# First attention layer: queries projected on token rows and normed there, scores two quarters behind

## The diff under test

Only the first attention layer takes the new paths. A quarter now projects one tile of 128 tokens for all four heads, with tokens on the partitions (the operands of the matmul are swapped). ScalarE squares the tile, VectorE sums it by head and scales, GpSimd takes the power, VectorE multiplies the tile by it, and TensorE turns it in four transposes one quarter later; ScalarE copies it out, and the scores of a tile are made two quarters behind its projection. The norm sums on TensorE are gone; scaling and mask become one VectorE instruction; the exponential moves from the second to the third quarter of a slot. The rounding of the query weights goes from GpSimd to ScalarE, by blocks of rows instead of heads, and their remainders stand before the split of V in GpSimd's stream.

```diff
         @block.gpsimd
+            def rest_wq(g, r):
+                pool.wait_ge(s["wq_hi"], g * KC + r + 1)
+                nc.gpsimd.tensor_tensor(wq_lo[:, r, :, :], wq_raw[:, r, :, :], wq_hi[:, r, :, :].bitcast(F32),
+                                        ALU.subtract).then_inc(s["wq_lo"], 1)
+
+            def reciprocal_norm(m, t):
+                pool.wait_ge(s["rvar"], m * TPS + t + 1)
+                nc.gpsimd.tensor_tensor(rr[:, :], rv[:, :], c.neghalf[:, 0:GROUP], ALU.pow).then_inc(s["rinv"], 1)
...
             def slot(g, j, new, soft, old):
                 m = g * SLOTS + j
+                if rms and new:
+                    for t in range(3):
+                        reciprocal_norm(m, t)
                 if soft:
-                    if rms:
-                        pool.wait_ge(s["rvar"], m)
-                        nc.gpsimd.tensor_tensor(rr[:, :], rv[:, :], c.neghalf[:, :], ALU.pow).then_inc(s["rinv"], 1)
                     pool.wait_ge(s["rcp"], m)
                     half = prob[:, (j - 1) % 2, :, :]
                     nc.gpsimd.tensor_tensor(half, half, over_keys(rc[:, :]), ALU.mult).then_inc(s["prob"], 1)
+                if rms and new:
+                    reciprocal_norm(m, 3)
+                    if isinstance(g, int) and m == 0:
+                        norm(3)
+                if rms and j == SLOTS - 1 and not isinstance(g, int):
+                    for r in range(KC):
+                        rest_wq(g + 1, r)
+                if soft:
                     split_v(m - 1, j - 1)
...
         @block.tensor
+            def project_tokens(m, g, j, t):
...
+                pe.wait_ge(s["q"], at("q", m * TPS + t - 1))
+                at_ = P * (TPS * (j % SLOTS) + t)
+                for r in range(KC):
+                    if j % SLOTS == 0 and t == 0:
+                        pe.wait_ge(s["wq_lo"], (g + j // SLOTS) * KC + r + 1)
+                    for i, (w, x) in enumerate(((wq_hi, xt_hi), (wq_lo, xt_hi), (wq_hi, xt_lo))):
+                        mm = nc.tensor.matmul(q_ps[t % 2][:, :, :].rearrange("p a q -> p (a q)"), x[:, r, at_:at_ + P],
+                                              w[:, r, :, :].rearrange("p h m -> p (h m)"),
+                                              start=r == 0 and i == 0, stop=r == KC - 1 and i == 2)
...
+            def turn_queries(tile, t):
+                pe.wait_ge(s["qn"], tile + 1)
+                for h in range(GROUP):
+                    tr = nc.tensor.transpose(q_ps[t % 2][:, 2 * h:2 * h + 2, :].rearrange("p b q -> p (b q)"), qn[:, h, :],
+                                             c.ident[:, :])
+                tr.then_inc(s["qt"], 1)
+
+            def scores_of_tile(m, j, tile, t):
+
+                pe.wait_ge(s["q"], at("q", tile + 1))
+                if t == 0:
+                    pe.wait_ge(s[f"k_in{j % 2}"], (m - j % 2) * 8 + 16)
+                    pe.wait_ge(scores_out, m + scores_lead)
+                for hp in range(2):
+                    for b in range(2):
+                        mm = nc.tensor.matmul(sc_ps[:, 4 * t + 2 * hp + b, :],
...
-                    if rms:
-                        nc.tensor.matmul(rs_ps[:, i:i + 1], columns(sq), ones[:, :], start=True, stop=True)
...
+            def slot_of_tokens(g, j, new, soft, old):
+                m = g * SLOTS + j
+                for t in range(TPS):
+                    if old:
+                        values(m - 2, j - 2, t)
+                    if new:
+                        project_tokens(m, g, j, t)
+                        for x in tiles_after(m, t):
+                            turn(x)
+                    tile = turned_at(m, t, new, soft)
+                    if tile is not None:
+                        turn_queries(tile, (t - 1) % TPS)
+                    if old and t < TPS - 1:
+                        transpose(m - 2, j - 2, t + 1)
+                    if soft and t == TPS - 1:
+                        transpose(m - 1, j - 1, 0)
+                    tile = scored_at(m, t, new, soft)
+                    if tile is not None:
+                        scores_of_tile(m - (t < 2), j - (t < 2), tile, (t - 2) % TPS)
+                    if old:
+                        output(m - 2, g, j - 2, t, [None] * GROUP)
...
         @block.scalar
+            def squares(m, t):
+                act.wait_ge(s["qmm"], m * TPS + t + 1)
+                act.wait_ge(s["ssum"], at("ssum", m * TPS + t))
+                nc.scalar.activation(sq[:, :, :].rearrange("p h m -> p (h m)"), q_ps[t % 2][:, :, :].rearrange("p a q -> p (a q)"),
+                                     ACT.Square).then_inc(s["sq"], 1)
...
+                    if j == SLOTS - 1 and t == TPS - 1 and not isinstance(g, int):
+                        act.wait_ge(s["wq_in"], (g + 1) * 16 + 16)
+                        for r in range(KC):
+                            if r < KC - 1:
+                                act.wait_ge(s["wq_free"], g * (KC - 1) + r + 1)
+                            else:
+                                act.wait_ge(s["qmm"], m * TPS + t + 1)
+                            wq_rounded(g + 1, r)
+                    if new:
+                        squares(m, t)
...
         @block.vector
+            def mean_squares(m, t):
+                dve.wait_ge(s["sq"], m * TPS + t + 1)
+                nc.vector.reduce_sum(rv[:, :], sq[:, :, :], AX.X).then_inc(s["ssum"], 1)
+                dve.wait_ge(s["ssum"], at("ssum", m * TPS + t + 1))
+                nc.vector.tensor_scalar(rv[:, :], rv[:, :], 1.0 / HD, EPS, ALU.mult, ALU.add).then_inc(s["rvar"], 1)
+
+            def scaled_queries(m, t):
+                dve.wait_ge(s["rinv"], m * TPS + t + 1)
+                dve.wait_ge(s["qt"], at("qt", m * TPS + t))
+                nc.vector.tensor_tensor(qn[:, :, :], q_ps[t % 2][:, :, :].rearrange("p a q -> p (a q)")
+                                        .rearrange("p (h m) -> p h m", h=GROUP),
+                                        rr[:, :].unsqueeze(2).to_broadcast([P, GROUP, HD]), ALU.mult).then_inc(s["qn"], 1)
```

More of the change, by code:

```diff
@@ L445, in stage_attention @@
         s = c.names(f"at{n}", "wq_in wo_in k_in0 k_in1 v_in row_in ones wq_hi wq_lo wo_hi wo_lo v_hi v_lo qmm q sq sc "
-                              "rvar rinv raw masked max shift exp sum rcp prob tr pthi ptlo pv othi otlo wo xacc "
+                              "wq_free ssum qn qt rvar rinv raw max shift exp sum rcp prob tr pthi ptlo pv othi otlo wo xacc "
                               "stats mean_var veps rstd xln ln_tr xt_hi xt_lo bo_in bo")
-        LEAD = {"q": 2, "sq": 2, "sc": 1, "raw": 1, "shift": 1, "ptlo": 2, "pv": 8, "otlo": 1, "wo": 2, "xacc": 1,
+        LEAD = {"q": 2, "ssum": 1, "qt": 1, "sc": 1, "raw": 1, "shift": 1, "ptlo": 2, "pv": 8, "otlo": 1, "wo": 2, "xacc": 1,
                 "xt_lo": 3}
@@ L466, in stage_attention @@
         if rms:
-            sq = sb("sq", [P, TPS * 2, GROUP, S])
-            rv, rr = sb("rv", [P, CMB]), sb("rr", [P, CMB])
+            sq, qn = sb("sq", [P, GROUP, HD]), sb("qn", [P, GROUP, HD])
+            rv, rr = sb("rv", [P, GROUP]), sb("rr", [P, GROUP])
             mask = sb("mask", [P, S])
-            ones = sb("ones", [P, 1])
         else:
@@ L479, in stage_attention @@
         pt_ps = pb("pt", [P, 512])
-        rs_ps = pt_ps[:, 256:256 + CMB]
         pv_ps = pb("pv", [P, 2, 512])
@@ L492, in turned, with turned_at, scored_at @@
             return (pv_ps[:, 0, :], pv_ps[:, 1, :], wo_ps[:, :])[t % 3].rearrange("p (k m) -> p k m", k=KC)
-        queries_out, scores_out = s["sq" if rms else "q"], s["raw" if rms else "shift"]
-        queries_lead, scores_lead = LEAD["q"], LEAD["raw"]
+        scores_out = s["raw" if rms else "shift"]
+        scores_lead = LEAD["raw"]
+        def turned_at(m, t, new, soft):
+            if t == 0:
+                return m * TPS - 1 if soft else None
+            return m * TPS + t - 1 if new else None
+        def scored_at(m, t, new, soft):
+            return (m * TPS + t - 2) if (soft if t < 2 else new) else None
         def tiles_after(m, h):
@@ L612, in slot @@
                     add_bias(3)
-                if j == SLOTS - 1 and not isinstance(g, int):
+                if not rms and j == SLOTS - 1 and not isinstance(g, int):
                     c.wait_alone("pool", pool, s["wq_in"], (g + 1) * 16 + 16)
@@ L632, in add_bias @@
                     nc.gpsimd.tensor_tensor(c.X[:, t, :], c.X[:, t, :], bo[:, :], ALU.add).then_inc(s["bo"], 1)
+            norm(0)
             if rms:
[L635 to L641, removed]
+                for r in range(KC):
+                    rest_wq(0, r)
+                norm(1)
+                norm(2)
+            else:
+                pool.wait_ge(s["wq_in"], 16)
+                for h in range(GROUP):
+                    split_wq(0, h)
+                    if h:
+                        norm(h)
             if not rms:
@@ L654, in turn @@
                 tr.then_inc(s["ln_tr"], 1)
```

(147 more changed lines are left out.)

## What the kernel has to compute

```python
x = x + _L2_xattn_ref(_layernorm(x), ctx_4096, mask, Wq, Wk, Wv, Wo, q_norm_w, k_norm_w)

q = (hidden_states @ Wq.T).reshape(bsz, q_len, H, HD).transpose(0, 2, 1, 3)
q = _rmsnorm(q, q_norm_w)          # xf * rsqrt(mean(xf * xf) + EPS) * w, over HD
...
scores = jnp.einsum('bhqd,bhkd->bhqk', q, k) * (1.0 / np.sqrt(HD))
scores = scores + attention_mask[:, :, :, :kv_len]
probs = jax.nn.softmax(scores, axis=-1)
out = jnp.einsum('bhqk,bhkd->bhqd', probs, v)
return out.transpose(0, 2, 1, 3).reshape(bsz, q_len, H * HD) @ Wo.T
```

## Where the time went without the edit

| | |
|---|---|
| time, median of 3 | 3660.62 us (3659.03 to 3661.18) |
| profiled execution: time / span | 3663.27 us / 3661.6 us |
| mean granted clock of TensorE, share of full | 0.945 |
| busy over the span: PE / DVE / ACT / POOL | 91% / 54% / 34% / 29% |
| first attention layer, score matmuls and norm sums | 1341.6 to 2348.5 us |
| in 1500 to 2200 us: one square on ACT (128x512) | 605 ns |
| one elementwise DVE instruction (128x512) | about 690 ns |
| one DVE scaling of the sums of squares (128x16) | 175 ns |

### Profiler output for the unedited kernel

The page is one execution under the profiler, slowest core; times in us unless marked ns, Lnnn a source line. Parts: engine busy times, 40 slices in busy tenths (PEclk is TensorE's granted clock), DMA queues, the critical chain, the costliest instruction groups (busy, mean ns, idle before and its releaser), DMA issues. The chain is left out here.

```text
span 3661.6 us, 52046 instructions
## 1 busy us (share of the span) xinstructions
PE 3331.0 (91%) x17696; PEld 2740.6 (75%) x17696; DVE 1992.6 (54%) x3287; ACT 1226.7 (34%) x2630; POOL 1048.6 (29%) x795
## 2 busy tenths in 40 slices
PE   5999778888877889999999999978999999999977
PEld 4888656666665658888888888756788888888744
DVE  6434388888846654444554444555544444444543
ACT  2222156666532223333333333312333333333311
POOL 1223233343420223233333323223412222132120
PEclk8999979999988889999999999988999999999967
DMA  4333410000001111111111111000111111111001
GB/s 140 99 102 94 123 47 13 17 11 17 9 10 48 58 31 45 49 37 46 37 32 49 37 49 37 12 9 26 53 49 37 52 54 37 49 37 55 15 15 46
DMA packets 169706, 163.17 MB, mean 45 GB/s; under 512 B 11600, under 2 KB 143312, under 8 KB 163104
## 3 DMA queue, kind: packets, MB, share of 16 engines
q1 hardware_dynamic: 169632, 162.23, 14.4%
HBM read 123.40 MB, written 38.80 MB: 44 GB/s over the span
## 5 line engine op out<-in xcount | busy, mean ns | idle before, releaser
L864 DVE TENSOR_TENSOR X<-X,at_ps_wo 128x512 f32<-128x512 f32 x256 | 175.9, 687 | 730.4 <-PE at_ps_wo L720 730.4
L720 PE MATMUL at_ps_wo<-at_wo_hi,at_ot_hi 128*128 128x512 f32 x1024 | 427.8, 418 | 19.3 <-DVE at_ot_lo L852 19.3
L609 POOL TENSOR_TENSOR at_prob<-at_prob,at_rc 128x1024 f32<-128x1024 f32 x64 | 121.8, 1903 | 1082.3 <-DVE at_rc L896 1082.3
L664 PE MATMUL at_ps_q<-at_xt_hi,at_wq_hi 128*128 128x512 f32 x1024 | 427.6, 418 | 2.8 <-DVE at_xt_lo L841 2.8
L664 PE MATMUL at_ps_q<-at_xt_lo,at_wq_hi 128*128 128x512 f32 x1024 | 405.9, 396 | 0.0
L664 PE MATMUL at_ps_q<-at_xt_hi,at_wq_lo 128*128 128x512 f32 x1024 | 405.2, 396 | 0.0
L785 ACT CAST at_ot_hi<-at_ps_pv 128x512 fp32r<-128x512 f32 x256 | 150.1, 586 | 761.1 <-PE at_ps_pv L707 760.7
L720 PE MATMUL at_ps_wo<-at_wo_hi,at_ot_lo 128*128 128x512 f32 x1024 | 400.8, 391 | 0.0
L720 PE MATMUL at_ps_wo<-at_wo_lo,at_ot_hi 128*128 128x512 f32 x1024 | 399.9, 391 | 0.0
L684 PE MATMUL at_ps_sc<-at_k,at_q 128*128 128x64 f32 x2048 | 349.5, 276 | 0.0
L684 PEld LDWEIGHTS at_ps_sc<-at_k,at_q 128*128 128x128 f32 x2048 | 302.3, 191 | 18.4 <-ACT at_q L773 0.5
(11 more groups left out here) (284 smaller groups left out, 7037.1 us busy)
## 6 DMA issues: line engine op xcount, KB each, us to landing
at_v_raw<-v_scratch SPq DMA_DIRECT2D x256, 128.0 KB, 3.0
v_scratch<-kv_vsb SPq DMA_DIRECT2D x32, 512.0 KB, 3.6
kT_scratch<-kv_kts SPq DMA_DIRECT2D x32, 512.0 KB, 4.1
at_wq_raw<-wq_dram SPq DMA_DIRECT2D x16, 1024.0 KB, 5.1
at_k<-kT_scratch SPq DMA_DIRECT2D x64, 256.0 KB, 2.7
at_wo_raw<-wo_dram SPq DMA_DIRECT2D x16, 1024.0 KB, 5.3
kv_kts<-wkv_dram SPq DMA_DIRECT2D x4, 1024.0 KB, 5.7
kv_ct<-ctxT_dram SPq DMA_DIRECT2D x16, 256.0 KB, 4.4
```

What stands on the lines that cost most here:

```text
L609: nc.gpsimd.tensor_tensor(half, half, over_keys(rc[:, :]), ALU.mult).then_inc(s["prob"], 1)
L664: mm = nc.tensor.matmul(q_ps[h % 2][:, :, :], w[:, r, h, :], x[:, r, 512 * (j % SLOTS):512 * (j % SLOTS) + 512], start=r == 0 and i == 0, ...
L720: mm = nc.tensor.matmul(wo_ps[:, :], x[:, t % 2, h, :], w[:, h, :], start=h == 0 and i == 0, stop=h == GROUP - 1 and i == 2)
L864: nc.vector.tensor_tensor(tile, tile, wo_ps[:, :], ALU.add).then_inc(s["xacc"], 1)
```

## Forecast, written ahead of the run

TensorE, busy at full clock, was taken to bound the first attention layer: a slot goes from 32.0 to 32.3 us with its wait (+9 us), seven longer waits add 40, drain 5: 3660.6 + 54 = 3715 us, range 3675 to 3760.

## Timing with the edit

New time over old: 1.0251, so slower.

The kernel after took 3749.8 us (3749.6 to 3756.8, 4 runs) against 3660.9 us before: slower, ratio 1.0251, 95% interval 1.0236 to 1.0265, or +88.9 us. The profiled execution spans 3747.8 us at a mean granted clock of 0.932.

What follows compares the result with a forecast made beforehand.

Steps and rivals of the forecast that it cites:

- TensorE's own work falls: First attention layer: norm sums removed, 3.6 us a slot, 16 transposes added, 1.9 us; 54 us less over the layer.
- A wait of 2.1 us for V in every slot: Slot end: GpSimd's chain to split V takes 6.3 us, TensorE has 4.2 to fill it; net +9 us over 31 slots.
- Seven longer waits, behind the weight remainders: Seven slots: four weight remainders (5.1 us) and one rounding (0.6) come before the V split, 5.7 x 7 = +40 us.
- The clock: TensorE after the waits: a lower clock would make it worse; no size given, nothing in the sum.
- A longer drain of the last slots: End of the first attention layer: the last slots drain longer, an estimated +5 us.
- The other side: GpSimd splits V early enough, TensorE stays fed: 3607 us, or about 3645 if only seven waits stay; chance of faster 0.13.

## Looking back

### Why the direction and the mechanism were right and the sum came out 35 us short

The main cause of the slower time is the place of one pair of GpSimd instructions. The change puts the split of V behind the fourth norm power of a slot, and in seven slots behind four weight remainders too, while TensorE needs the split V first thing in the next slot. Moving that split ahead of the fourth power, with nothing else touched, took the kernel from 3749.8 to 3619.7 us, 41 us faster than before the change.

- **TensorE's own work falls, forecast 54 us: right.** Its slot was forecast at 30.2 us against 32.0 with the norm sums. In the trace after, four quarters of 7.54 us (1714.41 to 1721.95) make 30.2 us, or 1.8 us less in each of 32 slots, 58 us. The four new transposes of a quarter take 0.43 us, 0.11 each, where 0.12 had been estimated.
- **A wait of 2.1 us for V in every slot: right.** It was summed link by link on the way from the end of the slot's fourth projection: 6.3 us until V is ready, and 4.2 us of TensorE's own work to fill them. The trace shows 1698.87 to 1705.17, which is 6.3 us, and waits of 1.98 to 2.01 us in the steady slots. A slot whose clock stayed full took 32.4 us (1778.34 to 1810.78), against a forecast 32.3; that is 2.3 us over 30.2, 0.27 more than the idle time, as the first matmuls behind a wait start further apart, about 8 us over 31 slots.
- **Seven longer waits, behind the weight remainders, 5.7 us more each: right in size.** The trace has seven waits of 7.41 us, 5.4 more than the short ones. All waits for V come to 101.6 us, against 31 x 2.1 + 40 = 105 forecast.
- **The clock: the step that failed.** The prediction said only that a lower clock behind the waits would make it worse, and put nothing in the sum. Behind all 7 long waits and 12 of the 20 waits of 2.0 us the projection matmuls start 0.43 us apart instead of 0.23, at a granted clock near a half. That is 1.2 GHz against 2.4. Over the layer 100.0 us of TensorE's busy time lie at the lower clock against 24.5 before; with 0.20 of each 0.43 us of it lost, that is an estimated 35 us, the size of the gap between the forecast +54 and the measured +89. With the waits filled by spare matmuls the clock stayed full and the kernel took 3710.0 us, 39.8 us less; 32.7 us of the difference between the profiled executions lie in the layer, 12 in the last stage, which this edit leaves alone. The Trainium skill, page "TensorE: Matmul & The Clock Gate", section "What's actually happening", says that the throttled state is the default and that activity releases it; the run with spare matmuls agrees, its clock reading 1.00 where the unfilled one read 0.94. The same page, section "Wait — 56ns, not 53.3ns?", has matmuls of 512 columns 426.7 ns apart at the lower level; the rows show 0.42 to 0.43 us.
- **A longer drain of the last slots, an estimated 5 us: too large.** From the last projection matmul to the first matmul of the next layer it is 63.6 us (2426.46 to 2490.07) against 62.9 before (2342.20 to 2405.13), 0.7 us more.
- **The other side, forecast at 3607 us if no wait came, or 3645 us if only the seven long ones stayed.** With the split of V ahead of the fourth power everywhere the kernel took 3619.7 us, the rest being 12 us of waits for the weight remainders, which then are not ready in time. With it ahead outside the seven slots alone the kernel took 3671.8 us: seven waits of 7.4 us with their clock, an estimated 63 us, eat the 58 gained. The 3645 counted each of the seven at 5.7 us and left out the 2.1 us that the power and the split cost there too, and the clock.

The sum with the measured parts: -58 (own work), +102 (waits for V), +8 (the start behind a wait), +35 (clock, an estimate from the trace), +1 (drain) is +88, against 88.9 between the medians and 85.3 in the layer of the traces. Beside the clock the forecast missed own work by -4 us, the waits with the start behind them by +5 and the drain by -4; that these nearly cancel is luck. What the clock costs is not settled beyond this kernel: in the kernel before, with only a wait of about 2.3 us added to 24 slots, the time grew by 2.5 us a wait beyond the waits, an estimated 2.2 of it the clock (53 us in all); in the changed kernel the clock behind the 23 short waits cost an estimated 27 us, 1.2 a wait. The low stretches are longer there, for one 1774.6 to 1781.4 us against 1706.5 to 1709.9 here. Why is open.

### What to carry to other kernels

When work is added to an engine's stream, look at what stands behind it in the same stream, and who needs that first; add up the chain from its last input to that consumer, and compare it with the consumer's own work in the meantime. Here an off-path engine that was 28% busy set the pace because one product was issued too late, and moving it ahead of the norm power (and in seven slots of the weight remainders) turned a loss of 89 us into a gain of 41. Where TensorE is fed without a gap at full clock, price a periodic wait above its own length: here 23 waits of 2 us cost 78 us, 3.4 us each.

### What was not expected of the hardware

Gaps of about 2 us, once in 34 us and with TensorE busy all the rest of the time, were enough for the granted clock to fall to the lower of its two levels. It did not fall behind each of them: slots with the same wait of 2.0 us took 34.0 us (1671.16 to 1705.17) when it fell and 32.4 us (1778.34 to 1810.78) when it didn't, and the cost did not grow with the wait: behind four of the seven waits of 7.4 us 0.9 to 1.1 us were lost and behind three 1.8 to 2.3, against 1.2 to 1.7 behind the waits of 2.0 where it fell (from the distances between the starts of the 512-column matmuls). In the long waits the clock fell while TensorE still stood idle, so part of the low stretch cost nothing, as in the last 4 us of the wait that ended at 1744.62:

```profile
1740.60:1744.60 4.00, 0.00 (x0) 0.01 (x1) 0.00 (x0) 0.00 (x0) 3.70 (x3) 0.50 0.00 0
```

Behind the short waits of the changed kernel the low stretch begins at the end of the gap or up to 1.6 us later, as at 1706.4, where the projection had already started four matmuls at 0.23 us. In the kernel before, the added waits of about 2.3 us in 24 slots cost 2.5 us more than themselves on average.
